# One round of statistics for two normalisations, and the weights' halves moved between engines, in the first stage of a transformer kernel

## What was changed

The statistics of `x` are taken once. The factor of the second normalisation follows from the variance of the first: with r = (var + eps)^-1/2, the second variance is var r^2, and `xg` is (x - mean) times r (var r^2 + eps)^-1/2, computed straight from `x`. GpSimd works out these factors; VectorE writes `xg`, and ScalarE writes `xn`. The upper halves of the weights, and the scaling of `Wo`, move from GpSimd to ScalarE; GpSimd keeps the lower halves. Turning, keys and values follow one order by chunk (`ORDER`; g is a pair of tiles of `xg`, x a pair of `xn`). The upper half of the keys is written by ScalarE with the scale in it. The tables `cos` and `sin` load behind the first two groups of weights. Semaphores get a prefix in their names. The added lines, cut:

```diff
+        ORDER = ("g0 g1 g2 g3 x0 x1 k0 v0 g4 g5 x2 x3 k1 v1 g6 g7 x4 x5 k2 v2 x6 x7 k3 v3").split()
+        TURNS = [e for e in ORDER if e[0] in "gx"]
+        TURN = {e: n for n, e in enumerate(TURNS)}
...
+            load_wide(0)
+            load_wide(1)
+            sp.dma_start(cos[:], io["cos"]).then_inc(s["rope_in"], 16)
+            sp.dma_start(sin[:], io["sin"]).then_inc(s["rope_in"], 16)
+            for n in range(2, 6):
...
+            own = Chain(pool, s["pool"])
+            own(pool.memset(mhalf[:], -0.5))
             own(pool.memset(mem.v[0][:, :, DH:DH + 1], 1 / (PSCALE * O_SCALE)))
+            pool.wait_ge(s["stat_ready"], NT)
+            own(pool.tensor_scalar(rstd[:], var, EPS, None, ALU.add))
+            own(pool.tensor_tensor(rstd[:], rstd[:], mhalf[:], ALU.pow))
+            own(pool.tensor_tensor(both[:], var, rstd[:], ALU.mult))
+            own(pool.tensor_tensor(both[:], both[:], rstd[:], ALU.mult))
+            own(pool.tensor_scalar(both[:], both[:], EPS, None, ALU.add))
+            own(pool.tensor_tensor(both[:], both[:], mhalf[:], ALU.pow))
+            pool.tensor_tensor(both[:], both[:], rstd[:], ALU.mult).then_inc(s["both_ready"], 1)
+            own(pool.tensor_tensor(shift[:], mean, rstd[:], ALU.mult))
+            pool.tensor_scalar(shift[:], shift[:], -1.0, None, ALU.mult).then_inc(s["rstd_ready"], 1)
+            def wide_low(n):
+                src, high, low = wide_parts(n)
+                pool.wait_ge(s["wide_high"], n + 1)
+                pool.tensor_tensor(low, src, high, ALU.subtract).then_inc(s["wide_free"], 1)
+            for n in range(8):
+                wide_low(n)
...
+            def normalise(t):
+                v.tensor_scalar(xg[:, t, :], mem.x[:, t, :], mv[:, t, 0:1], both[:, t:t + 1],
+                                ALU.subtract, ALU.mult).then_inc(s["xg_ready"], 1)
...
+            def x_low(e):
+                v.wait_ge(s["high"], TURN[e] + 1)
+                for j in range(KT):
+                    hi, lo = (x[:, j, columns(e)].rearrange("p (a c) -> p a c", a=2) for x in xT)
+                    ins = v.tensor_tensor(lo, square(e)[:, j], hi, ALU.subtract)
+                ins.then_inc(s["x_low"], 1)
+            def keys(i):
                 cs = slice(CH * i, CH * (i + 1))
+                a = ra[:, i % 2, :]
+                if i == 0:
+                    v.wait_ge(s["rope_in"], 2 * 16)
+                v.wait_ge(s["k_done"], i + 1)
+                v.tensor_tensor(a, KP[i % 2][:], cos[:, cs], ALU.mult).then_inc(s["k_free"], 1)
+                v.tensor_tensor(rb[0:64], KP[i % 2][64:P], sin[64:P, cs], ALU.mult).then_inc(s["k_free"], 1)
+                v.tensor_tensor(rb[64:P], KP[i % 2][0:64], sin[0:64, cs], ALU.mult).then_inc(s["k_free"], 1)
+                v.wait_ge(s["k_free"], 3 * (i + 1))
+                v.tensor_tensor(a, a, rb[:], ALU.add).then_inc(s["k_turned"], 1)
+                v.wait_ge(s["k_turned"], i + 1)
+            def keys_low(i):
+                cs = slice(CH * i, CH * (i + 1))
+                v.wait_ge(s["k_high"], i + 1)
+                own(v.scalar_tensor_tensor(mem.kT[1][:, cs], ra[:, i % 2, :], float(DH) ** -0.5, mem.kT[0][:, cs],
+                                           ALU.mult, ALU.subtract))
...
+            v.wait_ge(s["both_ready"], 1)
+            for t in range(NT // 2):
+                normalise(t)
+            for e in ORDER:
+                n = int(e[1])
+                if e[0] == "g":
+                    g_low(e)
+                    if n == 3:
+                        for t in range(NT // 2, NT):
+                            normalise(t)
+                elif e[0] == "x":
+                    x_low(e)
+                elif e[0] == "k":
+                    keys(n)
+                elif e[0] == "v":
+                    values(n)
+                    keys_low(n)
...
+            def turn(e):
+                n = int(e[1])
+                use = TURN[e]
+                pe.wait_ge(s["xg_ready" if e[0] == "g" else "xn_ready"], 2 * n + 2 + (e[0] == "g"))
+                if use >= 4:
+                    old = TURNS[use - 4]
+                    pe.wait_ge(s["g_low" if old[0] == "g" else "x_low"], int(old[1]) + 1)
...
+            own = Chain(act, s["wide_scaled"])
+            def wide_high(n):
+                src, high, low = wide_parts(n)
+                if n < 4:
+                    act.wait_ge(s[f"wide_in{n % 2}"], 4 * 16 * (n // 2 + 1))
+                else:
+                    act.wait_ge(s[f"wide_in{n % 2}"], 2 * 4 * 16 + 16 * (n // 2 - 1))
+                    own(act.activation(src, src, ACT.Copy, scale=WO_SCALE))
+                act.copy(high, src).then_inc(s["wide_high"], 1)
+            def normalise(n):
+                for t in (2 * n, 2 * n + 1):
+                    act.activation(xn[:, t, :], mem.x[:, t, :], ACT.Identity, bias=shift[:, t:t + 1],
+                                   scale=rstd[:, t:t + 1]).then_inc(s["xn_ready"], 1)
+            def high(e):
+                act.wait_ge(s["turned"], TURN[e] + 1)
                 for j in range(KT):
+                    dst = (xT if e[0] == "x" else mem.gxT)[0][:, j, columns(e)].rearrange("p (a c) -> p a c", a=2)
+                    if e[0] == "x":
+                        ins = act.copy(dst, square(e)[:, j])
                     else:
+                        ins = act.activation(dst, square(e)[:, j], ACT.Copy, scale=gam[:, j:j + 1])
+                ins.then_inc(s["high"], 1)
+            def keys(i):
+                act.wait_ge(s["k_turned"], i + 1)
+                act.activation(mem.kT[0][:, CH * i:CH * (i + 1)], ra[:, i % 2, :], ACT.Copy,
+                               scale=float(DH) ** -0.5).then_inc(s["k_high"], 1)
+            def values(i):
+                act.wait_ge(s["v_done"], i + 1)
+                act.copy(mem.v[0][:, 4 * i:4 * i + 4, 0:DH], VP[i % 2][:].rearrange("p (a c) -> p a c", a=4)).then_inc(s["v_high"], 1)
+            act.wait_ge(s["const_in"], 5 * 16)
+            wide_high(0)
+            wide_high(1)
+            act.wait_ge(s["rstd_ready"], 1)
+            normalise(0)
+            normalise(1)
+            for e in ORDER:
+                n = int(e[1])
+                if e[0] in "gx":
+                    high(e)
+                    if e[0] == "g" and n + 2 < NT // 2:
+                        normalise(n + 2)
+                elif e[0] == "k":
+                    keys(n)
+                else:
+                    values(n)
+                    if n < 3:
+                        wide_high(2 + n)
+            for n in range(5, 8):
+                wide_high(n)
...
```

More of the change, by code:

```diff
@@ L90, in setup_phase @@
         ps = lambda n, s, d=F32: ctx.enter_context(nc.psum_tensor(n, s, d))
-        sem = lambda n: ctx.enter_context(nc.semaphore(n))
+        sem = lambda n: ctx.enter_context(nc.semaphore("s0_" + n))
         xn = sb("xn0", [P, NT, D])
         xg = sb("xg", [P, NT, D])
-        st = sb("st0", [P, 2, NT, 6])
-        mv = sb("mv0", [P, 2, NT, 2])
-        rstd = sb("rstd0", [P, 2, NT])
+        st = sb("st0", [P, NT, 6])
+        mv = sb("mv0", [P, NT, 2])
+        var, mean = mv[:, :, 1], mv[:, :, 0]
+        rstd, both, shift = sb("rstd0", [P, NT]), sb("both0", [P, NT]), sb("shift0", [P, NT])
         mhalf = sb("mhalf0", [P, NT])
@@ L100, in setup_phase @@
         maskf = sb("maskf", [P, 2, P])
-        ra = sb("rope_a0", [P, CH])
-        rb = sb("rope_b0", [P, CH])
+        ra, rb = sb("rope_a0", [P, 2, CH]), sb("rope_b0", [P, CH])
         xT = [sb(f"xT0{part}", [P, KT, N], F16) for part in range(2)]
@@ L109, in setup_phase, with square, columns @@
         VP = [ps(f"VP{i}", [P, CH]) for i in range(2)]
[L110 to L117, removed]
-        block = ctx.enter_context(nc.Block())
-        ORDER = [("k", 0), ("k", 1), ("v", 0), ("v", 1), ("k", 2), ("v", 2), ("k", 3), ("v", 3)]
+        names = ("x_in0 x_in1 const_in rope_in wide_in0 wide_in1 wide_scaled wide_high wide_free x_out pool dve rstd_ready both_ready stat_ready "
+                 "xn_ready xg_ready turned high g_low x_low k_done k_free k_turned k_high k_low v_done v_high v_out")
+        s = {n: sem(n) for n in names.split()}
+        block = ctx.enter_context(nc.Block())
+        ORDER = ("g0 g1 g2 g3 x0 x1 k0 v0 g4 g5 x2 x3 k1 v1 g6 g7 x4 x5 k2 v2 x6 x7 k3 v3").split()
+        TURNS = [e for e in ORDER if e[0] in "gx"]
+        TURN = {e: n for n, e in enumerate(TURNS)}
+        LOWS = {e: [x for x in TURNS[:n + 1] if x[0] == e[0]] for n, e in enumerate(TURNS)}
+        def square(e):
+            return TP[TURN[e] % 4][:].rearrange("p (a k) c -> p k a c", a=2)
+        def columns(e):
+            n = int(e[1])
+            return slice(2 * P * n, 2 * P * (n + 1))
         @block.sync
@@ L125, in _ @@
             for i in range(NC):
[L126 to L133, removed]
+                sp.dma_start(mem.x[:, TPC * i:TPC * (i + 1), :], xv[:, TPC * i:TPC * (i + 1), :]).then_inc(s[f"x_in{min(i, 1)}"], 16)
```

(169 more changed lines are left out.)

## What the kernel has to compute

```python
xn = _layernorm(x, axis=-1)
# feed-forward part of layer 0 reads xn; its attention reads xn too and begins with
mu = jnp.mean(xn, axis=-1, keepdims=True)
var = jnp.var(xn, axis=-1, keepdims=True)
xg = (xn - mu) * jax.lax.rsqrt(var + EPS) * gamma
q = xg @ Wq                    # 16 heads of 128
k, v = split(xg @ Wkv)         # one head of 128
k = k * cos + _rotate_half(k) * sin
...
out = attention(q, k, v) @ Wo
```

## The kernel as it stood

| | before |
|---|---|
| median of three runs | 2316.98 us |
| profiled execution, its own time | 2312.04 us |
| its span in the profile | 2309.9 us |
| TensorE / VectorE / ScalarE / GpSimd busy, whole span | 84% / 80% / 51% / 45% |
| VectorE busy, 0 to 100 us | 76.4 us |
| ScalarE busy, 0 to 100 us | 17.2 us |
| GpSimd busy, 0 to 100 us | 45.7 us |
| first matmul of the next stage | 93.39 us |
| load of one group of `Wo` (512 KB), issue to landing, median | 3.8 us |

### Its profile

The page is one execution under the profiler, slowest core; times in us unless marked ns, Lnnn a source line. Parts: engine busy times, 40 slices in busy tenths (PEclk is TensorE's granted clock), DMA queues, the critical chain, the costliest instruction groups (busy, mean ns, idle before and its releaser), DMA issues. The chain is left out here.

```text
span 2309.9 us, 43236 instructions
## 1 busy us (share of the span) xinstructions
PE 1940.3 (84%) x17023; PEld 1247.8 (54%) x17023; DVE 1845.9 (80%) x2860; ACT 1180.9 (51%) x1514; POOL 1032.9 (45%) x890
## 2 busy tenths in 40 slices
PE   2599988999998999999689999756889999987778
PEld 1367777777777777777455555332335555532323
DVE  7699999999999999999387776596865555667883
ACT  1276666666666666666234343410445555553345
POOL 4445666666666666665110000527760000026661
PEclk9899999999999999999899999865999999998998
DMA  5099999999999999999850000217117444622331
GB/s 174 25 163 171 171 173 170 165 162 169 163 168 165 171 161 171 163 172 167 171 205 0 0 0 0 74 55 193 61 24 170 127 124 123 155 65 80 97 90 35
DMA packets 750407, 282.68 MB, mean 122 GB/s; under 512 B 683234, under 2 KB 738582, under 8 KB 748554
## 3 DMA queue, kind: packets, MB, share of 16 engines
q1 hardware_dynamic: 737930, 254.89, 56.1%
q0 software_dynamic: 12288, 25.21, 3.7%
HBM read 82.64 MB, written 46.33 MB: 56 GB/s over the span
## 5 line engine op out<-in xcount | busy, mean ns | idle before, releaser
L646 DVE TENSOR_TENSOR a_rows<-a_probs,a_rows 128x1024 f16<-128x1024 f32 x272 | 535.5, 2008 | 3.4 <-ACT a_rows L693 2.5
L1543 DVE TENSOR_REDUCE s_pmax<-s_MX 128x1 f32<-128x512 f32 (+3 forms) x640 | 365.4, 607 | 181.8 <-PE s_MX L1324 86.9
L685 ACT ACTIVATE a_probs<-a_S,a_negmax 128x1024 f32<-128x1024 f32 (+7 forms) x384 | 316.1, 862 | 327.0 <-DVE a_negmax L631 170.2
L1473 ACT ACTIVATE s_PT<-s_ST 128x1024 f32<-128x1024 f32 (+3 forms) x320 | 278.8, 895 | 359.2 <-PE s_ST L1346 200.0
L563 PE MATMUL a_S<-k_part,acc 128*128 128x512 f16 (+3 forms) x1920 | 386.2, 349 | 11.2 <-POOLq L497 6.5
L582 PE MATMUL a_O<-v_part,x 128*128 128x129 f16 x4368 | 275.3, 224 | 44.1 <-DVE a_out L640 35.3
L1220 POOL DMA_INDIRECT xT<-ye,take x128 | 131.0, 1023 | 402.0 <-DMA ye<-s_res 320.2
L1324 PE MATMUL s_MX<-s_ks,s_qs 102*128 102x512 bf16 (+3 forms) x640 | 228.2, 376 | 96.7 <-DVE s_pmax L1543 76.5
L582 PEld LDWEIGHTS a_O<-v_part,x 128*128 128x128 f16 x4368 | 264.4, 100 | 53.9 <-DVE a_out L640 42.2
L693 ACT CAST a_rows<-a_probs 128x1024 f16<-128x1024 f32 x272 | 271.8, 1048 | 17.3 <-DMA x<-a_rows 10.1
L629 DVE TENSOR_REDUCE a_piecemax<-a_S 128x1 f32<-128x1024 f32 (+7 forms) x256 | 252.7, 987 | 28.9 <-PE a_S L563 18.9
(11 more groups left out here) (200 smaller groups left out, 3211.5 us busy)
## 6 DMA issues: line engine op xcount, KB each, us to landing
xe<-zeros SPq DMA_DIRECT2D x8, 1024.0 KB, 16.0
s_rows<-xe SPq DMA_DIRECT2D x32, 256.0 KB, 3.1
ye<-s_res SPq DMA_DIRECT2D x32, 256.0 KB, 2.2
s_qs<-qd SPq DMA_DIRECT2D x96, 64.0 KB
s_wg<-in_gate SPq DMA_DIRECT2D x32, 192.0 KB, 3.3
s_wu<-in_up SPq DMA_DIRECT2D x32, 192.0 KB, 3.9
s_wd<-in_down SPq DMA_DIRECT2D x32, 192.0 KB, 4.2
s_ks<-kd SPq DMA_DIRECT2D x18, 256.0 KB, 9.1
```

What stands on the lines that cost most here:

```text
L646: v.tensor_tensor(rows[:, n % NR, HALF:], probs[:, n % NP, :], rows[:, n % NR, 0:HALF], ALU.subtract).then_inc(s["rows_low"], 1)
L685: ins = act.activation(probs[:, n % NP, here], S[USE["piece", n] % NS][:, here], ACT.Exp, bias=negmax[:, u % 4, e:e + 1])
L1473: act.activation(PT[:, u % 2, 2 * pr:2 * pr + 2, q0:CH], ST[pr][:, :, q0:CH], ACT.Exp).then_inc(s["exp_done"], 1)
L1543: ins = v.tensor_reduce(pmax[:, j % 2, hd, tt, r:r + 1], MX[n % 2][:, 0:w], AX.X, ALU.max)
```

## On the chip

The edit hardly moved the run time (-0.48%).

In interleaved runs on one chip the changed kernel takes 2304.97 us (median of six, 2301.88 to 2308.57) and the kernel before 2315.94 us (median of six). The ratio is 0.9952, with a 95% interval of 0.9937 to 0.9967: 11 us faster, 0.48%.

A forecast was written before the change was run, and what follows sets the result against it. The first stage, ended before by VectorE at 93.06 us, was taken to set the kernel's end; VectorE near 73 us and a 12 us tail put it near 84 us, so 2317 - 9 = 2308 us, range 2299 to 2317.

The forecast's parts named there:

- Attention starts as it did, so the end moves with the first stage's end: First stage into attention: the kernel's end moves with the stage's end, put near 84 us; about 9 us saved.
- VectorE's normalisations are slow beside GpSimd, and those left meet a GpSimd that is mostly idle: VectorE, first stage: one normalisation takes about 1 us beside GpSimd; five fit in 1.30 us with GpSimd idle.
- VectorE has less to do: VectorE, first stage: 16 normalisations (15.55 us), a second round of statistics and two steps per chunk of keys removed.
- Two roots delay the first normalisation to about 23 us: Before the first normalisation: two roots (2.94 us each) and small products move it from 18.8 to about 23 us.
- ScalarE becomes the busy one: ScalarE, first stage: 32 upper halves at 470 ns, 16 normalisations at 0.45 us, eight weight halves at about 1.05 us.
- The order by chunk has the first two chunks through near 55 us and VectorE at 73 us: First stage, new order: first two chunks through near 55 us, VectorE ends near 73 us instead of 93.
- A normalisation on ScalarE takes 0.45 us: ScalarE, first stage: each of its 16 normalisations estimated at 0.45 us.
- The weights form a tail of 12 us: 2.1 + 2.1 + 4 + 2.1 + 2.1: End of first stage: 2.1 us ScalarE, 2.1 GpSimd, about 4 transfer, then 2.1 and 2.1; 12 us in all.
- The slower way: normalisations stay at 1 us, and the last loads queue behind the stores: First stage: tail 20 us, stage ends near 98 us, kernel takes about 2322 us; slower given 0.08.

## Review

### Why the prediction was right

The main cause, outright: in the first stage VectorE ended 23.3 us earlier (69.79 instead of 93.06 us), because work was taken off it and the normalisations left to it met less of GpSimd's work; a tail of weights behind it on ScalarE, GpSimd and the queue of loads gave 11.2 us back, so that attention's first matmul came 12.1 us earlier (81.28 instead of 93.39 us); the kernel became 11 us faster (2315.94 to 2304.97 us).

- *Attention starts as it did, so the end moves with the first stage's end.* Held: 12.1 us at attention's first matmul, 9.8 us in the profiled span, 11 us in the medians. Attention's first matmul with the keys followed 10.81 us behind its first matmul of all, against 10.80 us before.
- *VectorE's normalisations are slow beside GpSimd, and those left meet a GpSimd that is mostly idle.* The first half held, the second only in part. Of the sixteen left, eight had two lower halves of GpSimd beside them and took 6.29 us; the other eight had none and took 2.66 us. Together that is 8.95 us, where five in 1.30 us, the rate forecast for an idle GpSimd, would make about 4.2 us. With only the upper halves of the weights given to ScalarE, and all else as before, the 32 normalisations fell from 29.96 to 17.76 us, VectorE ended at 81.59 us and the kernel took 2302.22 us, against 2316.01 us for the kernel before and 2304.88 us for the changed one. The Trainium skill, "SBUF — State Buffer", section "Who interferes with whom", says that VectorE's two-port operations, `tensor_scalar` among those that can be such, and GpSimd take turns at a port pair that the one which issues first holds for its whole instruction. This case's trace agrees: a normalisation took 401 ns at the least and up to 2219 ns beside GpSimd, whose lower half took about 2.1 us.
- *VectorE has less to do.* Held: with 16 normalisations and a second round of statistics put back, 11.6 us of busy time, VectorE ended at 78.39 instead of 69.79 us and the next stage began 8.5 us later. With GpSimd instead of ScalarE writing all the upper halves again, and the last loads asked for ahead of the stores, VectorE still ended at 72.74 us, 20.3 us ahead of the kernel before.
- *Two roots delay the first normalisation to about 23 us.* Held: 22.34 us, after a wait of 6.00 us.
- *ScalarE becomes the busy one.* Only in part: up to 80 us ScalarE was busy for 36.0 us, but VectorE still for 45.3 us.
- *The order by chunk has the first two chunks through near 55 us and VectorE at 73 us.* The chunks were through at 53.13 us. VectorE's end was mis-sized by 3.2 us: 69.79 us, and that is most of why the stage's end was put at 84 us and came at 80.9. The order itself was worth nothing: with all turning put ahead of keys and values VectorE ended at 69.64 us and attention began at 81.09 us.
- *A normalisation on ScalarE takes 0.45 us.* It took 0.597 us. What that cost is not shown; VectorE did wait for ScalarE in the stage, among others for 5.0 us in all ahead of the values.
- *The weights form a tail of 12 us: 2.1 + 2.1 + 4 + 2.1 + 2.1.* Held almost term by term: 68.30 to 80.94 us, 12.6 us. With the last loads asked for ahead of the stores and the upper halves moved into ScalarE's waits, attention began at 72.95 us, and the kernel took 2297.29 us, 7.3 us less than the kernel with the order undone in the same group of runs.
- *The slower way: normalisations stay at 1 us, and the last loads queue behind the stores.* The first half did not happen (8.95 us for 16). Of the second there was a trace: ScalarE waited 2.98 us for the seventh group's load. But when it was through with that group it still waited 1.06 us for the last load, which had had to wait for a free buffer; so the last load set the end.

In part the nearness of the number is luck. The normalisations on VectorE and those on ScalarE both took longer than forecast, and VectorE still ended 3.2 us early: something else in the forecast of its 73 us was put too high, and no run shows what.

What stays open is how the 23.3 us divide. Relief from GpSimd's upper halves alone moved VectorE's end by 11.5 us, and all the rest without that relief by 20.3 us, in a kernel whose last loads also came ahead of the stores. The two overlap, as a normalisation that is taken away can no longer be stretched. The shorter steps for the keys were not run by themselves.

### What to carry to other kernels

When one engine stretches another's instructions, moving its work elsewhere can be worth as much as removing instructions: handing ScalarE the eight upper halves, with the scaling of four, made the kernel before as fast as the whole rebuilding of the stage. But such gains do not add up, and the move can bring a cost of its own. Once the work was off VectorE, the kernel with these halves on GpSimd (2298.65 us) and the one with them on ScalarE (2297.29 us) could not be told apart, both with the last loads ahead of the stores. So measure each part of a change against the others in place.

When a stage ends with its last engine, ask what work is queued behind the last product on the engines that were not the bottleneck, and whether its loads wait for a buffer or behind a store; here such a tail took back half of what VectorE had gained. An order that overlaps more need not be worth anything: here it moved VectorE's end by 0.15 us.

### What the runs showed of the hardware

The Trainium skill, "SBUF — State Buffer", section "Who interferes with whom", says that a VectorE instruction with two inputs in SBUF also meets a GpSimd instruction that reads SBUF. This case's trace agrees: in the kernel with the last loads ahead of the stores, the addition in the rotation of the keys, 0.69 us in the changed kernel, took 2.21 us where it began at 67.68 us inside a lower half of GpSimd that ran from 67.22 to 69.34 us. So moving GpSimd's work away from the normalisations can bring it beside other steps that it stretches.

After the change TensorE's granted clock was low when attention began, and that did not delay attention's chain. The windows after (stretch, its length, busy time and instructions of PE, PEld, DVE, ACT and POOL, granted clock, DMA) show the clock:

```profile
60.00:70.00 10.00, 0.00 (x0) 0.00 (x0) 6.66 (x12) 6.17 (x11) 2.12 (x1) 0.67 0.49 188
70.00:80.00 10.00, 0.00 (x0) 0.00 (x0) 0.00 (x0) 4.64 (x5) 5.42 (x3) 0.50 0.44 127
```

Without a matmul for 22.60 us it fell to 0.50, the level of 1.2 GHz, and attention's first 48 matmuls then took 5.28 us; before, after 5.33 us of idle, they took 4.33 us. The long pause is not needed for that: with only the upper halves given to ScalarE, 48 matmuls took the same 5.28 us after 5.70 us of idle. And the matmuls that follow with the keys wait for GpSimd's queue (POOLq), so that they came no later behind the first, before (two lines) and after:

```profile
93.39 4.33 PE L544 MATMUL a_S<-gxT,wq_part 128*128 128x128 f16 x48 [5.33 <-PEq L88]
104.19 5.30 PE L563 MATMUL a_S<-k_part,acc 128*128 128x512 f16 x12 [6.47 <-POOLq L497]
...
92.09 5.30 PE L625 MATMUL a_S<-k_part,acc 128*128 128x512 f16 x12 [5.53 <-POOLq L559]
```
